# Sixteen-head attention in units of two heads and one tile: masked product read from PSUM, sums on TensorE, fewer warm matmuls, new turn lists

## The chip, the cores and the metric

The kernel runs on all 8 cores of one Trainium2 chip, each with two of the 16 sequences. The metric is the device time of the slowest core, in microseconds.

## What is computed

A decoder of six stages, each followed by a residual sum and a layer norm, on x of 16 x 256 x 128 (a core holds B = 2 sequences of S = 256 tokens, D = 128): A local-window and latent attention; B three iterations of slot attention with a GRU over a context of 1601 rows; C a sixteen-head attention with switched value and output projections; D a selective state-space scan; E a cross attention of 8 heads over 1857 keys; F a switched feed-forward layer. The change is in stage C, whose reference is:

```python
q = jnp.einsum('btc,hdc->bhtd', x, Wq); k = jnp.einsum('btc,hdc->bhtd', x, Wk)
w, sel = jax.lax.top_k(jnp.einsum('btc,hec->bthe', x, Ws), 2)
mix_v = jnp.einsum('bthk,bthke->bthe', sigmoid(w), one_hot(sel, 8))
v = jnp.einsum('bthe,bted->bhtd', mix_v, jnp.einsum('btc,edc->bted', x, Wv))
probs = softmax(jnp.einsum('bhid,bhjd->bhij', q * DH ** -0.5, k), axis=-1)
attn = jnp.einsum('bhij,bhjd->bihd', probs, v)
_, sel_o = jax.lax.top_k(jnp.einsum('btc,hec->bthe', x, Wd), 2)
res = jnp.einsum('bthe,bthd,efd->bthf', one_hot(sel_o, 8).sum(axis=3), attn, Wo)
return res.sum(axis=2)
```

with H = 16 heads of DH = 64 and 8 experts. So each token's head outputs are added into eight sums of 64 numbers, one for each expert, by a mask of 8 x 16 zeros and ones (`z.w`), and the 512 numbers go through one matmul with Wo.

## The kernel before

Each stage of each sequence is written as four generators, one for each engine (`c_tensor` L1314, `c_vector` L1466, `c_scalar` L1520, `c_pool` L1570 and their like for the other stages). A `yield` ends a step. `weave` (L74) writes one engine's instructions by a list of turns in `TURNS` (L26), which a planner made: `p3` writes the next three steps of the first sequence, `q2` two of the second, `w4` four warm matmuls (`warm_tensor`, L1382: a 128x128 product of the identity into a spare half of PSUM bank 3, which nobody reads), `h` and `k` the late context of the two sequences, `s` the setup. Every engine then runs its list in order, and waits on semaphores that count named marks. The second sequence is ahead of the first from stage B on, until D; in E the first one is ahead.

Stage C before, for each sequence: an xT transpose, matmuls for the gates, the value projections and for queries and keys (L1337); on the vector engine twelve selection steps (`c_pick`, L1391) that end in the output mask `z.w` and, with the gate, in the mixing weights `z.mix` (L1482). GpSimd multiplies mixing weights and projections in eight products of 128x2048 (L1584), and the vector engine sums each over the experts into `z.v` (L1428), which holds eight heads at a time. Then come the heads, one after the other over both token tiles: scores of a pair of heads (L1349, TensorE, in banks 0 and 1), negated row maxima (L1491, vector), exponentials with row sums (L1548, ACT), four transposes into bank 2 (L1360), a copy to SBUF (L1556, ACT), four output matmuls into bank 2 (L1368), the reciprocal of the row sums (L1503, vector), and two scaled copies into `z.att` (L1561, ACT). The transposes of the next head wait for those copies, since they write bank 2. When eight heads are there, the masked sums follow: products of 128x2048 by GpSimd (L1600, six a sequence) or the vector engine (L1464, two a sequence), their sums over eight heads on the vector engine (L1450, eight a sequence), an addition of the two halves (L1459), four transposes a tile (L1374), a copy, and the output projection (L1379). The layer norm of every stage is `norm_vector_1`, `norm_scalar` and `norm_vector_2` (L529 to L576).

Stage D (`d_vector`, L1688) makes products from PSUM (L1781, L1799) and scans (L1790) on the vector engine. Stage E works in keys (L1902), values (L1918), scores (L1955), transposes (L1970) and products (L1984) on TensorE, with maxima on the vector engine (L2084) and exponentials on ACT (L2177).

Of the kernel before, what the change touches and what calls it, by code (L numbers as in the profile page):

```python
# [20 lines left out]
KEEP_WARM = (456, 0)  # L21
# [22 lines left out]
    "vector":  # L44
# [24 lines left out]
    "pool":  # L69
        "p2 q2 h1 k1 p1 q1 p1 q1 p1 q1 p1 q1 p1 q1 p2 q2 h2 k2 q6 p6 q3 p2 q3 p4 q2 p2",  # L70
}

# [41 lines left out]
def build(nc, w, out, known):  # L115
# [4 lines left out]
    with ctx:  # L120
# [365 lines left out]
        def sequence(seq):  # L486
# [827 lines left out]
            def c_tensor(pe):  # L1314
# [25 lines left out]
                for n in range(CH + 1):  # L1340
# [11 lines left out]
                    if n >= 1:  # L1352
# [3 lines left out]
                        if h:  # L1356
                            pe.wait_ge(*at(f"C.att{h - 1}"))
# [1125 lines left out]
```

## Time and profile before

| | us |
|---|---|
| median of 3 runs (831.93 to 835.25) | 832.52 |
| the profiled execution, its own time | 830.59 |
| its span on core 0, the slowest (others 820.6 to 828.3) | 828.7 |
| TensorE busy (share of the span) | 730.5 (88%) |
| vector engine busy | 585.4 (71%) |
| ACT busy | 368.0 (44%) |
| GpSimd busy | 166.6 (20%) |
| granted TensorE clock, mean over the span | 0.929 |

The busy times are averages over six stages with different limits: what a change is worth is read from the stretch in which it lies and from the wait that ends last there. A busy TensorE is not TensorE at its peak, since matmuls are pipelined.
### The profile page before, as it was taken

The page shows a single profiled execution, that of the slowest core. Times are in us where ns is not written, and L with a number is a line of the kernel's source. Part 1 is how long each engine was busy: PE and PEld are TensorE (multiplying, and loading weights), DVE is VectorE, ACT ScalarE, POOL GpSimd, SP SyncE. Part 2 cuts the span into 40 slices and gives each one's busy share as a digit, 9 for nine tenths or more (in the row PEclk, how much of TensorE's full clock was granted, in tenths as well). Part 3 has the DMA queues.
Part 4 walks back from the last instruction along what each step waited for, and adds up shares of the span by engine and source line. Part 5 has one row for each costly group of instructions (what it writes and reads, how often), then busy time and mean ns, then how long its engine had stood idle before and what let it go on. Part 6 is the DMA issues. An engine that isn't in the chain of part 4 may idle for free.

```text
span 828.7 us, 13102 instructions; the slowest of 8 cores (820.6 to 828.7 us)
## 1 busy us (share of the span) xinstructions
PE 730.5 (88%) x5056; PEld 555.9 (67%) x5056; DVE 585.4 (71%) x1244; ACT 368.0 (44%) x887; POOL 166.6 (20%) x78
## 2 busy tenths in 40 slices
PE   4779999989989799997768798999999999999974
PEld 3546687978868588987766565456666666676641
DVE  5687668475679976789989999975455455453287
ACT  1214446565661456852113532145545546546510
POOL 2113332000006669898600000000000000000000
PEclk9786959999999899999799899999999999999985
DMA  5750000000000000000000000000000000000000
GB/s 139 176 121 1 2 1 1 1 1 1 1 1 1 0 2 2 1 1 2 1 0 2 1 1 0 1 1 1 1 2 1 2 1 1 2 1 2 1 1 13
DMA packets 20922, 10.10 MB, mean 12 GB/s; under 512 B 5806, under 2 KB 20604, under 8 KB 20860
## 3 DMA queue, kind: packets, MB, share of 16 engines
q1 hardware_dynamic: 20860, 9.26, 4.8%
q8 instruction: 40, 0.66, 0.4%
q14 instruction: 22, 0.18, 0.1%
HBM read 9.00 MB, written 0.26 MB: 11 GB/s over the span
## 4 chain that ended last, share of the span: by engine, by line
PE 57%; DVE 26%; ACT 7%; issue 5%; POOL 4%; SPq 1%; DMA 0%; DVEq 0%; ACTq 0%; POOLq 0%
PE ps L1970 7%; PE ps L1984 7%; PE ps L1955 7%; PE ps L1918 3%; PE ps L999 3%; PE ps L1902 3%; DVE area L1790 3%; PE ps L990 3%; POOL area L1600 3%; PE ps L635 3%; DVE area L1464 3%; PE ps L718 2%; DVE area L1428 2%; DVE area L1450 2%; DVE area L1781 2%
## 5 line engine op out<-in xcount | busy, mean ns | idle before, releaser
L2084 DVE CUSTOM_DVE_ANT_0 area<-ps,area 128x512 f32<-128x512 f32 (+1 forms) x128 | 81.1, 683 | 55.7 <-PE ps L1955 55.7
L1388 PE MATMUL ps<-ident 128*128 128x128 f32 x912 | 119.1, 282 | 0.0
L1388 PEld LDWEIGHTS ps<-ident 128*128 128x128 f32 x912 | 113.1, 198 | 3.9 <-issue 2.9
L2186 ACT ACTIVATE area<-ps 128x512 f32<-128x512 f32 (+1 forms) x128 | 69.6, 568 | 103.0 <-PE ps L1970 102.8
L1584 POOL TENSOR_TENSOR area<-area 128x2048 f32<-128x2048 f32 x16 | 71.5, 4518 | 138.3 <-DVE area L1482 135.7
L1970 PEld LDWEIGHTS ps<-ident,area 128*128 128x128 f32 (+1 forms) x480 | 52.5, 141 | 46.3 <-issue 25.1
L1970 PE MATMUL ps<-ident,area 128*128 128x128 f32 (+1 forms) x480 | 72.4, 282 | 3.5 <-ACT area L2177 2.3
L1984 PE MATMUL ps<-area 128*64 128x128 f32 (+1 forms) x960 | 71.4, 281 | 0.1
L1955 PE MATMUL ps<-area 64*128 64x512 f32 (+1 forms) x256 | 61.5, 584 | 0.0
L1600 POOL TENSOR_TENSOR area<-area 128x2048 f32<-128x2048 f32 x12 | 57.7, 4888 | 13.4 <-ACT area L1561 9.7
L1984 PEld LDWEIGHTS ps<-area 128*64 128x64 f32 (+1 forms) x960 | 50.9, 136 | 13.8 <-issue 12.5
L2177 ACT ACTIVATE area<-area 128x1857 f32<-128x1857 f32 x32 | 58.7, 1836 | 0.5 <-DVE area L2129 0.3
L1244 ACT ACTIVATE area<-ps,area 128x256 f32<-128x256 f32 (+1 forms) x78 | 36.1, 472 | 20.9 <-DVE area L1190 20.6
L1548 ACT ACTIVATE c_prob<-ps,area 128x256 f32<-128x256 f32 x64 | 29.9, 478 | 33.9 <-DVE area L1491 33.9
L1826 ACT ACTIVATE area<-area,d_A 128x255 f32<-128x255 f32 x64 | 26.9, 495 | 39.4 <-DVE area L1790 37.5
L999 PEld LDWEIGHTS ps<-area 128*128 128x128 f32 (+1 forms) x312 | 40.1, 191 | 4.2 <-DVE area L1182 1.9
L999 PE MATMUL ps<-area 128*128 128x129 f32 (+1 forms) x312 | 41.5, 276 | 0.9 <-DVE area L1182 0.9
L1450 DVE TENSOR_REDUCE area<-area 128x256 f32<-128x2048 f32 x16 | 35.9, 2275 | 7.0 <-POOL area L1600 6.9
L990 PE MATMUL ps<-area 128*128 128x256 f32 (+1 forms) x156 | 39.3, 381 | 1.3 <-ACT area L1244 0.9
L1428 DVE TENSOR_REDUCE area<-area 128x256 f32<-128x2048 f32 x16 | 36.3, 2277 | 2.5 <-POOL area L1584 2.4
L1929 DVE COPY area<-ps 128x512 f32<-128x512 f32 (+2 forms) x30 | 16.2, 556 | 29.2 <-PE ps L1918 29.1
L936 POOL TENSOR_TENSOR area<-area 96x1024 f32<-96x1024 f32 (+1 forms) x12 | 21.0, 1751 | 78.5 <-DVE area L746 78.5
(349 smaller groups left out, 1392.0 us busy)
## 6 DMA issues: line engine op xcount, KB each, us to landing
area<-in_ctx SPq DMA_DIRECT2D x4, 768.0 KB
kvT<-in_L_ffn_Wq SPq DMA_DIRECT2D x1, 512.0 KB, 5.3
kvT<-in_L_ffn_Wk SPq DMA_DIRECT2D x1, 512.0 KB, 5.7
e_wkv<-in_L_xattn_w_kv SPq DMA_DIRECT2D x1, 512.0 KB, 4.8
f_we<-in_L_ffn_We SPq DMA_DIRECT2D x1, 512.0 KB
e_mask<-in_mask_BxS_bf SPq DMA_DIRECT2D x2, 200.1 KB, 7.8
X<-in_x SPq DMA_DIRECT2D x2, 128.0 KB, 3.5
kvT<-in_L_ffn_Wv SPq DMA_DIRECT2D x1, 256.0 KB, 6.1
```

The costliest lines, as they stand in the source:

```text
L990: o = pe.matmul(B_SCORES[g % 2][0:rows(m), S * (m % 2):S * (m % 2) + S], z.pT[:, P * m:P * m + rows(m)], z.qk, start=True, stop=True)
L999: o = pe.matmul(pa[:, 1, S * j:S * j + P + 1], z.att[0:rows(m), m % B_RING, P * j:P * j + P], z.pw[0:rows(m), m % B_RING, :], start=m == 0 ...
L1388: pe.matmul(ph[:, S:S + P], ident[:, :], ident[:, :], start=True, stop=True)
L1428: mark(v, "vector", v.tensor_reduce(z.v[:, i, 4 * (j % 2):4 * (j % 2) + 4, :], z.e[m % 2].rearrange("p (h d e) -> p h d e", h=4, e=CE), AX ...
L1584: mark(g, "pool", g.tensor_tensor(z.e[n % 2].rearrange("p (h d e) -> p h d e", h=4, e=CE), over(z.mix[:, i, 4 * j:4 * j + 4, :].unsqueeze( ...
L1600: mark(g, "pool", g.tensor_tensor(to, weights, heads, ALU.mult), f"C.prodo{n}")
L1955: m = pe.matmul(pf[:, r, 0:hi - lo], SE.qT[64 * r:64 * r + 64, p, P * i:P * i + P], SE.kT[64 * r:64 * r + 64, lo:hi], start=True, stop=True)
L1970: m = pe.transpose(ph[0:erows(t), P * (2 * (t % 2) + r):P * (2 * (t % 2) + r) + P], SE.s[n % 2][:, r, P * t:P * t + erows(t)], ident[:, :])
L1984: m = pe.matmul(pf[64 * r:64 * r + 64, 2, P * i:P * i + P], SE.v[0:erows(t), t, 64 * r:64 * r + 64], SE.pT[g % E_RING][0:erows(t), t % 2, ...
L2084: mark(v, "vector", v.tensor_tensor_reduce(out=z.s[n % 2][:, r, lo:hi], in0=pf[:, r, 0:hi - lo], in1=z.neg[:, lo:hi], scale=1.0, scalar=z. ...
L2177: mark(a, "scalar", a.activation(z.s[n % 2][:, r, :], z.s[n % 2][:, r, :], ACT.Exp, bias=z.nmx[:, n, r:r + 1], accum_out=z.rs[:, n, r:r + ...
L2186: mark(a, "scalar", a.activation(z.pT[g % E_RING][0:q, 0:len(t), :, :].rearrange("p t r q -> p (t r q)"), ph[0:q, 0:2 * P * len(t)], ACT.C ...
```

## The change

- A unit of stage C is two heads of one 128-token tile (`CU` = 16 units a sequence, the first eight for tile 0), in place of one head of both tiles. Scores, maxima, exponentials, transposes, copy and output matmuls keep their number and their sizes.
- The scaled copies into `z.att` are gone. The vector engine scales the mask of the two heads by the reciprocals of the row sums (`C.wn`, 128x16, all in SBUF) and multiplies the result with the two heads' outputs read from bank 2 (`C.prod`, 128x1024). The products of GpSimd (L1600), L1464, the sums L1450 and the additions L1459 are gone.
- TensorE adds the products up and turns them at the same time: eight matmuls a unit, with the product as weights and the identity as moving operand, all eight units of a tile into bank 3, after one matmul with a row of zeros over the whole bank. ACT copies the bank to SBUF once a tile. The four transposes a tile (L1374) are gone.
- The next unit's transposes wait for `C.prod`, in place of the scaled copies. The values of a sequence are all kept, so the eighth value sum is needed by the seventh unit, where it was needed by the thirteenth head.
- The warm matmuls are 245 in place of 456, and the turn lists of all engines are new: cut here, but for the stretch of TensorE's list that holds stage C.

```diff
-KEEP_WARM = (456, 0)
+KEEP_WARM = (245, 0)
...
     "tensor":
...
+        "p1 w4 q9 p1 q4 p1 q1 w3 q1 w12 p2 w4 p1 q2 p1 w2 p1 w1 p3 q1 p1 q2 p1 q1 p1 q1 p1 q1 p1 q1 p1 q1 p1 q1 p1 q1 p1 "
+        "q1 p1 w3 p1 w20 q1 w4 q2 w6 q2 w4 q1 w8 p2 q2 w10 q2 w6 q2 w3 q1 w8 p1 w6 q2 w4 p1 q2 p1 q2 p3 q1 p2 q2 p2 w4 q2 "
+        "p1 q3 w7 q4 w16 q3 w2 p1 w4 p2 q4 p2 q3 p1 q2 p2 q2 p2 q3 p2 q3 p1 q3 p4 q4 p3 q1 p2 q1 p4 q1 p1 q1 p7 q2 p2 q1 "
+        "p7 q3 p2 q3 p5 q3 p1 q3 p4 q3 p3 q2 w8 q3 p1 w2 q2 p1 q2 w3 p1 w8 q1 p1 q4 w1 q2 w2 p2 w1 q2 p1 w16 p3 q2 p3 w4 "
...
     "pool":
-        "p2 q2 h1 k1 p1 q1 p1 q1 p1 q1 p1 q1 p1 q1 p2 q2 h2 k2 q6 p6 q3 p2 q3 p4 q2 p2",
+        "p2 q2 h1 k1 p1 q1 p1 q1 p1 q1 p1 q1 p1 q1 p2 q2 h2 k2 q8 p8",
...
+        CU = CP * TT
+        CQ = CU // TT
...
+        zero_row = sb("zero_row", [1, P], BF16)
...
+            g.memset(zero_row[:, :], 0.0).then_inc(s_pool, 1)
...
+                for n in range(CU + 1):
+                    if n < CU and n % 2 == 0:
+                        yield
+                        pe.wait_ge(*at(f"C.exp{n - 1}" if n else f"C.qk{C_QK - 1}"))
+                        i, g = divmod(n // 2, 4)
+                        for c in range(2):
                             for r in range(2):
+                                m = pe.matmul(pc[:, r, S * c:S * c + S], z.q[64 * r:64 * r + 64, 2 * g + c, P * i:P * i + P],
+                                              z.k[64 * r:64 * r + 64, 2 * g + c, :], start=True, stop=True)
                         m.then_inc(*done("tensor", f"C.s_p{n}"))
                     if n >= 1:
+                        u = n - 1
+                        i, g, r = u // CQ, u % CQ // 2, u % 2
+                        yield
+                        pe.wait_ge(*at(f"C.exp{u}"))
+                        if u:
+                            pe.wait_ge(*at(f"C.prod{u - 1}"))
+                        for c in range(2):
                             for j in range(TT):
+                                m = pe.transpose(pc[:, 2, S * c + P * j:S * c + P * j + P], cp_[u % 2][:, c, P * j:P * j + P], ident[:, :])
+                        m.then_inc(*done("tensor", f"C.pT_p{u}"))
+                        if u:
+                            yield
+                            c_sums(pe, u - 1)
+                        yield
+                        if i == 0 and r == 0:
+                            pe.wait_ge(*at(f"C.v{2 * g + 1}"))
+                        pe.wait_ge(*at(f"C.pT{u}"))
+                        for c in range(2):
+                            for j in range(TT):
+                                m = pe.matmul(pc[:, 2, CD * c:CD * c + CD], ct_[u % 2][:, c, P * j:P * j + P], z.v[:, j, 4 * g + 2 * c + r, :], start=j == 0, stop=j == TT - 1)
+                        m.then_inc(*done("tensor", f"C.o_p{u}"))
+                yield
+                c_sums(pe, CU - 1)
...
+            def c_sums(pe, u):
+
+                z = SC_
+                k = u % CQ
+                if u == 0:
+                    pe.wait_ge(*at("H.f3"))
+                    pe.wait_ge(*at("setup.sel0"))
+                elif k == 0:
+                    pe.wait_ge(*at("C.gT0"))
+                if k == 0:
+                    pe.matmul(ph[:, :], zero_row[:, :], d_sel[0:1, 0:4, :].rearrange("p s q -> p (s q)"), start=True, stop=False)
+                pe.wait_ge(*at(f"C.prod{u}"))
+                for r in range(2):
+                    for c in range(4):
+                        m = pe.matmul(ph[:, P * c:P * c + P], z.prod[u % 2][:, r, 2 * c:2 * c + 2, :].rearrange("p e d -> p (e d)"), ident[:, :],
+                                      start=False, stop=k == CQ - 1 and r == 1 and c == 3)
+                m.then_inc(*done("tensor", f"C.sum_p{u}"))
...
+            def c_prod_vector(v, u):
 
                 z = SC_
+                v.wait_ge(*at(f"C.o_p{u}"))
+                v.wait_ge(*at(f"C.wn{u}"))
...
+                mark(v, "vector", v.tensor_tensor(z.prod[u % 2], over(z.wn[:, u % 2, :, :].unsqueeze(3), [P, 2, CE, CD]),
+                                                  over(pc[:, 2, 0:P].rearrange("p (c d) -> p c d", c=2).unsqueeze(2), [P, 2, CE, CD]), ALU.mult), f"C.prod{u}")
...
+                for n in range(CU + 1):
+                    if n < CU:
+                        yield
+                        c_max_vector(v, n)
+                    if n >= 1:
+                        u = n - 1
+                        i, h = u // CQ, 4 * (u % CQ // 2) + u % 2
+                        yield
+                        v.wait_ge(*at(f"C.exp{u}"))
+                        mark(v, "vector", v.reciprocal(z.rs[:, u, :], z.rs[:, u, :]), f"C.rs{u}")
+                        yield
+                        v.wait_ge(*at(f"C.rs{u}"))
+                        mark(v, "vector", v.tensor_tensor(z.wn[:, u % 2, :, :], z.w[:, i, :, h:h + 3:2].rearrange("p e c -> p c e"),
+                                                          over(z.rs[:, u, :].unsqueeze(2), [P, 2, CE]), ALU.mult), f"C.wn{u}")
+                        yield
+                        c_prod_vector(v, u)
+                        if n + 1 < CQ:
                             yield
+                            c_v_vector(v, n + 1)
```

## Rows read from the trace of the kernel before

**Rows 1.** stretches of the profile: busy us (instructions) of each engine, granted clock, DMA
```profile
256.00:430.00 174.00, 148.59 (x1147) 135.29 (x1144) 148.21 (x138) 73.52 (x244) 129.20 (x28) 0.94 0.00 1
430.00:538.00 108.00, 91.18 (x482) 62.22 (x482) 103.88 (x183) 34.11 (x81) 0.00 (x0) 0.95 0.00 1
538.00:790.00 252.00, 248.30 (x2080) 166.31 (x2076) 129.03 (x391) 136.48 (x218) 0.00 (x0) 1.00 0.01 1
...
380.00:400.00 20.00, 13.84 (x104) 13.27 (x104) 19.97 (x8) 3.64 (x12) 10.50 (x3) 0.84 0.00 1
```

**Rows 2.** groups of DVE instructions from 256 to 538: count | busy us, mean ns | idle before
```profile
L1428 DVE TENSOR_REDUCE area<-area 128x256 f32<-128x2048 f32 x16 | 36.3, 2277 | 2.5 <-POOL area L1584 2.4
L1450 DVE TENSOR_REDUCE area<-area 128x256 f32<-128x2048 f32 x16 | 35.9, 2275 | 7.0 <-POOL area L1600 6.9
L1464 DVE TENSOR_TENSOR area<-area 128x2048 f32<-128x2048 f32 x4 | 23.7, 5944 | 0.0
L1491 DVE TENSOR_REDUCE area<-ps 128x2 f32<-128x512 f32 x32 | 21.6, 677 | 10.0 <-PE ps L1349 9.8
```

**Rows 3.** timeline of DVE and of POOL in stage C: start, us, instruction
```profile
255.83 0.43 DVE L1482 TENSOR_TENSOR area<-area 128x256 f32<-128x256 f32 x1
256.37 4.46 DVE L529 SCALAR_TENSOR_TENSOR lnt<-lnt 128x2 f32<-128x2 f32 x1
...
256.33 17.84 POOL L1584 TENSOR_TENSOR area<-area 128x2048 f32<-128x2048 f32 x4 [124.10 <-DVE area L1482]
...
380.03 12.63 DVE L1464 TENSOR_TENSOR area<-area 128x2048 f32<-128x2048 f32 x1
```

**Rows 4.** timeline of DVE and of POOL in stage A
```profile
25.34 2.00 DVE L810 TENSOR_TENSOR area<-ps,a_lmask 128x512 f32<-128x512 f32 x3
...
25.50 1.47 POOL L936 TENSOR_TENSOR area<-area 96x768 f32<-96x768 f32 x1 [0.38 <-DVE area L746]
```

**Rows 5.** the expert product of stage F, line 2290: duration ns, min/median/max
```profile
L2290 DVE TENSOR_TENSOR area<-ps,area x4: 1194/1214/1226, 799.9 to 819.2; 128x1024 f32<-128x1024 f32 x4
```

**Rows 6.** timeline of TensorE in stage C, output matmuls back to back
```profile
324.47 1.90 PE L1368 MATMUL ps<-area 128*128 128x64 f32 x16
```

**Rows 7.** groups of TensorE matmuls from 256 to 431
```profile
L1388 PE MATMUL ps<-ident 128*128 128x128 f32 x556 | 73.7, 285 | 0.0
L1368 PE MATMUL ps<-area 128*128 128x64 f32 x256 | 33.9, 279 | 1.3 <-ACT area L1556 1.2
L1360 PE MATMUL ps<-ident,c_prob 128*128 128x128 f32 x128 | 20.5, 289 | 8.6 <-ACT area L1561 6.9 <-ACT c_prob L1548 1.6
L1349 PE MATMUL ps<-area 64*128 64x256 f32 x124 | 17.6, 401 | 0.0
```

**Rows 8.** stage E: groups of matmuls from 538 to 790; timeline at its start
```profile
L1970 PE MATMUL ps<-ident,area 128*128 128x128 f32 (+1 forms) x480 | 72.4, 282 | 3.5 <-ACT area L2177 2.3 <-ACT area L2186 0.8
L1984 PE MATMUL ps<-area 128*64 128x128 f32 (+1 forms) x960 | 71.4, 281 | 0.1
L1955 PE MATMUL ps<-area 64*128 64x512 f32 (+1 forms) x256 | 61.5, 584 | 0.0
L1918 PE MATMUL ps<-e_wkv,kvT 128*128 128x128 f32 (+1 forms) x240 | 33.5, 284 | 0.0
L1902 PE MATMUL ps<-kvT,e_wkv 128*128 128x512 f32 (+1 forms) x54 | 26.1, 565 | 0.0
...
527.88 0.60 DVE L576 TENSOR_SCALAR X<-res,lnt 128x128 f32<-128x128 f32 x2
...
537.51 1.13 PE L1955 MATMUL ps<-area 64*128 64x512 f32 x4
```

**Rows 9.** timeline of DVE: the last operation of a slot iteration, L1157
```profile
213.73 0.42 DVE L1157 TENSOR_TENSOR area<-area 128x256 f32<-128x256 f32 x1
...
233.83 0.40 DVE L1157 TENSOR_TENSOR area<-area 128x256 f32<-128x256 f32 x1
...
250.07 0.42 DVE L1157 TENSOR_TENSOR area<-area 128x256 f32<-128x256 f32 x1
```

More of the change, by code:

```diff
@@ L1348, in c_tensor @@
                             for r in range(2):
-                                m = pe.matmul(pc[:, r, S * i:S * i + S], z.q[64 * r:64 * r + 64, n // 2, P * i:P * i + P],
-                                              z.k[64 * r:64 * r + 64, n // 2, :], start=True, stop=True)
+                                m = pe.matmul(pc[:, r, S * c:S * c + S], z.q[64 * r:64 * r + 64, 2 * g + c, P * i:P * i + P],
+                                              z.k[64 * r:64 * r + 64, 2 * g + c, :], start=True, stop=True)
@@ L1367, in c_tensor @@
+                        for c in range(2):
                             for j in range(TT):
-                                m = pe.matmul(pc[:, 2, CD * i:CD * i + CD], ct_[h % 2][:, j, P * i:P * i + P], z.v[:, j, h % 8, :], start=j == 0, stop=j == TT - 1)
-                        m.then_inc(*done("tensor", f"C.o_p{h}"))
+                                m = pe.matmul(pc[:, 2, CD * c:CD * c + CD], ct_[u % 2][:, c, P * j:P * j + P], z.v[:, j, 4 * g + 2 * c + r, :], start=j == 0, stop=j == TT - 1)
@@ L1370, in c_tensor @@
+                        m.then_inc(*done("tensor", f"C.o_p{u}"))
+                yield
+                c_sums(pe, CU - 1)
                 for i in range(TT):
-                    yield
-                    pe.wait_ge(*at(f"C.add{i}"))
-                    for c in range(4):
-                        m = pe.transpose(pc[:, i, P * c:P * c + P], z.g[:, i, 2 * c:2 * c + 2, :], ident[:, :])
-                    m.then_inc(*done("tensor", f"C.gT_p{i}"))
                     yield
@@ L1378, in c_tensor @@
                     for c in range(4):
-                        m = pe.matmul(pc[:, 2, P * i:P * i + P], z.gT[:, i, c, :], c_woT[:, c, :], start=c == 0, stop=c == 3)
+                        m = pe.matmul(pc[:, 0, P * i:P * i + P], z.gT[:, i, c, :], c_woT[:, c, :], start=c == 0, stop=c == 3)
                 m.then_inc(*done("tensor", "C.y_p"))
+            def c_sums(pe, u):
[14 more added lines that the diff above has]
+                m.then_inc(*done("tensor", f"C.sum_p{u}"))
             def warm_tensor(pe):
@@ L1461, in c_prod_vector @@
-            def c_prod_vector(v, n):
-                to, weights, heads = c_prod_operands(n)
-                mark(v, "vector", v.tensor_tensor(to, weights, heads, ALU.mult), f"C.prodo{n}")
+                v.wait_ge(*at(f"C.o_p{u}"))
+                v.wait_ge(*at(f"C.wn{u}"))
+                if u == 1:
+                    v.wait_ge(*at("H.f3"))
+                if u >= 2:
+                    v.wait_ge(*at(f"C.sum_p{u - 2}"))
+                mark(v, "vector", v.tensor_tensor(z.prod[u % 2], over(z.wn[:, u % 2, :, :].unsqueeze(3), [P, 2, CE, CD]),
+                                                  over(pc[:, 2, 0:P].rearrange("p (c d) -> p c d", c=2).unsqueeze(2), [P, 2, CE, CD]), ALU.mult), f"C.prod{u}")
@@ L1514, in c_vector @@
                 yield
                 v.wait_ge(*at("C.y_p"))
-                yield from norm_vector_1(v, "C", pc[:, 2, 0:S].rearrange("p (i d) -> p i d", i=TT), X)
+                yield from norm_vector_1(v, "C", pc[:, 0, 0:S].rearrange("p (i d) -> p i d", i=TT), X)
                 yield
@@ L1540, in c_scalar @@
                     mark(a, "scalar", a.activation(dst[:, m - m % 2:m - m % 2 + 2, :].rearrange("p a b -> p (a b)"), pc[:, m % 3, :], ACT.Copy), f"C.qk{m}")
-                for n in range(CH + 1):
-                    if n < CH:
+                yield
+                for n in range(CU + 1):
+                    if n < CU:
                         yield
@@ L1546, in c_scalar @@
                             a.wait_ge(*at(f"C.pT_p{n - 2}"))
-                        for i in range(TT):
-                            m = a.activation(cp_[n % 2][:, i, :], pc[:, n % 2, S * i:S * i + S], ACT.Exp, bias=z.mx[:, n, i:i + 1], accum_out=z.rs[:, n, i:i + 1])
-                            mark(a, "scalar", m, f"C.exp{n}" if i == TT - 1 else f"C.expa{n}")
+                        for c in range(2):
+                            m = a.activation(cp_[n % 2][:, c, :], pc[:, n % 2, S * c:S * c + S], ACT.Exp, bias=z.mx[:, n, c:c + 1], accum_out=z.rs[:, n, c:c + 1])
+                            mark(a, "scalar", m, f"C.exp{n}" if c == 1 else f"C.expa{n}")
@@ L1559, in c_scalar @@
-                        a.wait_ge(*at(f"C.rs{h}"))
-                        for i in range(TT):
-                            m = a.activation(z.att[:, i, :, h], pc[:, 2, CD * i:CD * i + CD], ACT.Copy, scale=z.rs[:, h, i:i + 1])
-                            mark(a, "scalar", m, f"C.att{h}" if i == TT - 1 else f"C.atta{h}")
-                for i in range(TT):
-                    yield
-                    a.wait_ge(*at(f"C.gT_p{i}"))
-                    mark(a, "scalar", a.activation(z.gT[:, i, :, :].rearrange("p c q -> p (c q)"), pc[:, i, :], ACT.Copy), f"C.gT{i}")
+                        a.wait_ge(*at(f"C.pT_p{u}"))
@@ L1567, in c_scalar, with c_turned_scalar @@
+                        if u >= 2:
+                            a.wait_ge(*at(f"C.o_p{u - 2}"))
+                        mark(a, "scalar", a.activation(ct_[u % 2][:, :, :].rearrange("p j i -> p (j i)"), pc[:, 2, :], ACT.Copy), f"C.pT{u}")
+                        if u == CQ:
+                            yield
+                            c_turned_scalar(a, 0)
+                yield
+                c_turned_scalar(a, 1)
                 yield
                 yield from norm_scalar(a, "C")
+            def c_turned_scalar(a, i):
+                a.wait_ge(*at(f"C.sum_p{CQ * i + CQ - 1}"))
+                a.wait_ge(*at("C.v7"))
+                mark(a, "scalar", a.activation(SC_.gT[:, i, :, :].rearrange("p c q -> p (c q)"), ph[:, :], ACT.Copy), f"C.gT{i}")
```

125 lines of the change are left out of this document (20 added, 105 removed), and 73 rows, old and new, of the table TURNS.

## The prediction

> **What bounds the kernel now.** I read the stretches first, then the groups of instructions by engine in the stretch that the change rewrites, then the timelines there.
>
> Times are from the start of the profiled execution (span 828.7 us, own time 830.59, 1.93 below the median of 832.52; I count against the span and move the median by the same amount). C is the sixteen-head attention, D the recurrent scan behind it, E the cross attention. Stage C fills 256 to 430, D of both sequences runs to about 538, then E to 790 [rows 1]. In E TensorE is busy 248.3 of 252 us at full clock: E is matmul-bound. In D the vector engine is busy 103.9 of 108. In C no single engine is full: DVE 148.2 of 174, TensorE 148.6, but 73.7 of that are warm matmuls [rows 7], ACT 73.5, GpSimd 129.2. Of the DVE time there, 35.9 us are the sums of the masked output (L1450) and 23.7 us four products (L1464) [rows 2].
>
> What the reader must see next is a wait between DVE and GpSimd. While GpSimd multiplies (four products end to end in 17.84 us, 4.46 each), a DVE operation on 128x2 elements took 4.46 us, and one L1464 12.63 [rows 3]. All of these read SBUF alone. DVE operations with one input in PSUM ran at full speed beside GpSimd: three L810 in 2.00 us, across a GpSimd operation from 25.50 to 26.97 [rows 4]. The reductions, 2.27 us each under products all the time, did not wait either [rows 2].
>
> The Trainium skill states this as a rule (SBUF — State Buffer, "Who interferes with whom"): a DVE instruction with two SBUF inputs contends with a GpSimd instruction that reads SBUF, one with at most one SBUF input doesn't. It speaks against this change, which adds 32 tiny two-input operations; the trace agrees, with 4.46 us. Without such waits the sum below would end some 30 us earlier, as the second rival has it.
>
> **The change, part by part.** p is the first sequence, q the second, as in the turn lists. A unit is now two heads of one 128-token tile; there are 16 a sequence, 32 in all.
>
> Removed. GpSimd: the 12 output products; its 16 value products (4.46 us each, 71 us) stay. DVE: L1450 (35.9), L1464 (23.7) and four short adds. ACT: 64 scaled copies; its ACT time was hidden, being busy 73.5 of 174. TensorE: 16 transposes, and 211 of 456 warm matmuls.
>
> Added on DVE: 32 products from PSUM of 1024 elements. The nearest row is the expert product, same size and sources, 1.21 us [rows 5]: 39 us. It is so near that I take it. Bounds: 0.67 us, a PSUM product of half the size [rows 4], and 1.35, two maxima over 512 elements of PSUM [rows 2]. Also 32 weight scalings of 16 elements, 0.16 us alone and up to 4.5 under a product. So DVE work alone is 60 us less and 44 more: about 16 us saved. That isn't the main effect.
>
> Added on TensorE: 8 float32 matmuls a unit for the sums, two passes each. A pass costs 0.11 us: 16 output passes back to back last 1.90, of which the last one's own 0.28 is latency [rows 6]. So 16 passes take 1.8 us. With four transposes (20.5/32 = 0.64 with gaps, 0.5 without), eight output passes (33.9/32 = 1.06, or 0.9) and scores (17.6/31 = 0.57) [rows 7] a unit comes to 3.8 us. 32 units are 122 us of matmul work where 72 stood (20.5+33.9+17.6), in place of the 73.7 us of warm ones. The two zero-row matmuls are a microsecond. The other setup additions lie ahead of the first load's end and cost nothing; if that cover were gone, one memset of a row, under 0.3 us.
>
> The turns. I counted the new lists out by hand against the parts' steps. In stage C they place 115 of the 245 warm matmuls, all while q alone has units or p makes its first; 55 stand before, 75 in D and E. None is left where both are in full course. And the two sequences drift apart. Before, q led by 16.2 us at the end of the slot stage (233.83 against 250.07), and an iteration is 36.3 us (213.73 to 250.07) [rows 9]. Now q's last update stands right behind p's one before the last: a lead of some 33 us. The same work shared otherwise puts q 8.5 us earlier: q's mixing weights (L1482), at 255.8 before [rows 3], come at 247. And q's D now stands between p's units, q's E between p's D.
>
> From there, by the DVE order of the new list:
> - 247, to p's mixing weights: +70. q's first two value sums end at 4.5+2.3 and 9.0+2.3 us. Then each unit's value sum is followed by two-input operations of p's tail or the scaling, and one of these sits out the running 4.46 us product; the next product starts only after the next sum: 4.5 + 4.2 of free DVE work = 8.7 us a unit, four times. With p's selection (8 us) and three more units, 70.
> - p's weights to q's end of C: +67. Three scalings wait for products (21 us in all till both are in course), then TensorE is the bound, 11 units at 3.8 = 41, less what of them runs before, 40, and 6 for copy, projection and normalisation.
> - q's D beside p's last 11 units: DVE 11x1.21 + 11 maxima and scalings at 0.85 + two value sums 4.5 + norm 2 + q's D 47 (half of 103.9 less 9 of E) = 76, +4 for hand-offs: +80. TensorE has 11x3.8 = 42 there and q's D, which is under 40 (both D's, with their warm matmuls, 91.2 in 108 [rows 1]): nearly full too.
> - p's D: 47 + q's E operations on DVE 15 + 12 us of chain waits, now that no other D fills them: +74.
> So p leaves D at 247+70+67+80+74 = 538.
>
> From D's end to the first scores of E took 9.0 us (528.5 to 537.5) [rows 8], so p's scores start at 547, where the first sequence's started at 537.5. But q is then ahead in E. The list has, before p's first scores, of q's: 8 score chunks, 8 key chunks, 4 value chunks, 8 transpose groups, 7 product groups. At 61.5/64, 26.1/27, 33.5/30, 72.4/128 and 71.4/128 us each [rows 8], with 1.9 for the queries, that is 7.7+7.7+4.5+4.5+3.9+1.9 = 30.2 us; the groups sum to 274 where the engine was busy 248 [rows 1], so 27.4 us of time. In a matmul-bound stage this is gained whole. The end comes at 547 + (828.7 - 537.5) - 27.4 = 810.8. The tail of the later sequence is as before.
>
> Some of q's E work will stand in p's way in order on TensorE and DVE, and 70 warm matmuls (two passes each, 0.22 us, 16 us) lie between D's; the list sets them where it expects TensorE idle, and I take 1.5 us for both. Result: span 812.3, 16.4 us less, and the median at 816.1.
>
> The break-even is p leaving D at 556: 828.7 - 27.4 of head start.
>
> **Rivals.**
> 1. Hand-offs (slower). In each unit transposes, sums, output and the product all use one PSUM bank in turn: the transposes of the next unit wait for DVE's product, and DVE's product may wait behind a scaling that waits for GpSimd. TensorE, in order, stands. For it: TensorE already stood 6.9 us ahead of the transposes for the bank's last reader [rows 7]. Against: the other sequence's 0.9 to 1.8 us fill it. It decides from 0.6 us more a unit over some 27 units (16 us); at 1.2 us a unit the end is 816+32 = 848.
> 2. The DVE-GpSimd waits don't come, as the small operations slip between products, or TensorE hides them: 22 us in the first phase and 8 in the second go: 816-30 = 786, and with half of them 800.
> 3. The clock. Its granted share was 0.84 in 380 to 400, so part of that stretch at the lower level of 1.2 GHz, with TensorE busy 13.8 of 20 us [rows 1]. Where p's units thin out it may fall likewise. A tenth of the 147 us of phases two and three, where TensorE is nearly the bound, at half speed adds 8 to 14: 824 to 830.
> 4. The change doesn't free what it says: DVE is as full as before (76+62 us of the last two phases are unchanged work), and q's head start only delays p's D by as much as it gains in E: 832, no change. For it: DVE-bound D with E's maxima between its scans.
>
> **How the numbers follow.** Forecast 0.45 at 816.1; rival 2 0.18 (800); rival 3 0.10, of which 0.07 still faster; rival 4 0.10; rival 1 0.17. A measurement can tell about 0.5% (4 us) from no change. Faster by more, below 828.4: 0.45+0.18+0.07 = 0.70. Within: 0.10+0.03 = 0.13. Slower: 0.17. Range: the PSUM product's bounds are 32x0.54 = 17 less and 32x0.14 = 4 more, about half of it on the path; with rival 2's half case at 800 the low end is 796; the high end takes in rivals 3 and 4 and the first third of rival 1: 838.
>
> **What would show it.** GpSimd ends for good near 375 and carries only 16 products. The 32 scalings have a mean far over 0.16 us, the maximum near 4.5. The 32 PSUM products are 1.21 us each, with no wait in them. C of q ends near 384, p's D near 538; q's first E scores stand some 40 us before p's. TensorE in E stays over 98% busy. I am wrong if p leaves D after 556, if the granted clock falls below 0.9 between 320 and 470, or if the sums' passes are over 0.12 us.

## The result, and the profile after

The changed kernel takes 822.59 us (median of 4 runs, 819.51 to 824.39) where the kernel before takes 832.22: a ratio of 0.9875, 95% interval 0.9854 to 0.9895. It is faster by 9.6 us. The forecast was 816.1, with a range of 796 to 838. The sign and the range held, and 6.5 us of the gain did not come. The execution that was profiled took 824.39 us with a span of 822.4, on core 6.

The cores first: span and mean granted TensorE clock of each core of the changed kernel.

```profile
core 0: 816.6 us, clock 0.952
...
core 4: 812.1 us, clock 0.960
...
core 6: 822.4 us, clock 0.941
```

The time is that of the slowest core, and that is not the same core as before. Core 0, whose rows the prediction used, went from 828.7 to 816.6, 12.1 us less, and the median of the eight from 826.7 to 816.8, 9.9 us less. A core's number says little: core 4 is the fastest here, with 812.1, and the slowest of the next execution, with 822.2. The slowest span of the four executions was 822.4, 822.2, 819.0 and 817.5.

The stretches of core 6: length, busy us (instructions) of TensorE, its weight loads, DVE, ACT and GpSimd, granted clock, DMA share, GB/s. The bounds are ends of stages: q's and p's mixing weights, the end of q's C, of p's C, and p's first scores. They answer to [rows 1].

```profile
250.00:322.00 72.00, 67.59 (x489) 60.80 (x488) 64.89 (x77) 26.23 (x70) 35.80 (x9) 0.95 0.00 1
322.00:388.00 66.00, 61.71 (x526) 57.61 (x525) 59.41 (x74) 23.02 (x75) 35.65 (x8) 1.00 0.00 1
388.00:470.00 82.00, 68.24 (x446) 54.10 (x446) 69.51 (x117) 31.02 (x85) 0.00 (x0) 0.96 0.00 1
470.00:556.00 86.00, 78.08 (x439) 50.35 (x437) 73.94 (x163) 31.12 (x67) 0.00 (x0) 1.00 0.00 1
556.00:775.00 219.00, 215.17 (x1827) 144.43 (x1826) 105.76 (x310) 119.87 (x187) 0.00 (x0) 1.00 0.01 1
```

Where both sequences are in C (322 to 388), TensorE is busy 61.7 and DVE 59.4 of 66 us, so both rows are nearly full. But a row counts an instruction that stands and waits as busy: 14 us of DVE's 59.4 are its weight scalings (L1495) waiting, 16.7 us for 14 of them that take 0.17 each otherwise. In E TensorE is busy 215.17 of 219 us, 98.3%.

The groups of DVE instructions from 250 to 556, for [rows 2]: count | busy us, mean ns | idle time before them, and what ended it.

```profile
L1460 DVE TENSOR_TENSOR area<-area,ps 128x1024 f32<-128x1024 f32 x32 | 38.6, 1214 | 7.8 <-PE ps L1370 7.3
L1443 DVE TENSOR_REDUCE area<-area 128x256 f32<-128x2048 f32 x16 | 36.5, 2279 | 1.2 <-POOL area L1574 1.2
...
L1495 DVE TENSOR_TENSOR area<-area 128x16 f32<-128x16 f32 x32 | 27.1, 853 | 0.1
L1449 DVE TENSOR_REDUCE area<-ps 128x2 f32<-128x512 f32 x32 | 21.6, 680 | 0.0
```

The products cost what [rows 5] said, 1.21 us. The 32 scalings (L1495) have a mean of 853 ns, a median of 172 and a maximum of 4026: some 22 us of this row is waiting. The instructions that GpSimd's products hold up are shown with e1 below. The sums' passes, 16 back to back on TensorE, and GpSimd's last product:

```profile
372.77 1.95 PE L1395 MATMUL ps<-ident,area 128*128 128x128 f32 x16
```

```profile
365.77 4.50 POOL L1574 TENSOR_TENSOR area<-area 128x2048 f32<-128x2048 f32 x1 [5.62 <-DVE area L1443]
```

With 0.28 us for the last, a pass is 1.67/15 = 0.11 us. GpSimd is free from 370.3, forecast near 375.

The start of stage E on TensorE: q's first scores, and p's.

```profile
489.02 1.13 PE L1931 MATMUL ps<-area 64*128 64x512 f32 x4 [0.72 <-ACT area L1887]
...
555.18 1.13 PE L1931 MATMUL ps<-area 64*128 64x512 f32 x4
```

q starts E 66 us ahead of p, where in the kernel before p started it first, at 537.5 [rows 8]. Ends of the stages in us, read off the timelines:

| | forecast | core 0 | core 6 |
|---|---|---|---|
| q's mixing weights | 247 | 247.3 | 249.6 |
| p's mixing weights | 317 | 319.1 | 321.8 |
| q's C | 384 | 385.9 | 388.5 |
| p's C | 464 | 465.6 | 469.8 |
| p's D | 538 | 540.4 | 544.6 |
| p's first scores, start | 547 | 550.9 | 555.2 |
| end of the span | 812.3 | 816.6 | 822.4 |

### The profile page after: what moved, and what is told of

Its sections match the earlier page's. It is cut to its first block and busy times, and to the rows that moved or that the text cites. A ratio compares the mean times of both kernels' runs of the same rounds, so it can differ in the third digit from the quotient of the medians.

```text
span 822.4 us, 13214 instructions; the slowest of 8 cores (812.1 to 822.4 us)
## 1 busy us (share of the span) xinstructions
PE 736.6 (90%) x5134; PEld 560.1 (68%) x5134; DVE 576.1 (70%) x1284; ACT 354.7 (43%) x823; POOL 109.2 (13%) x67
## 5 line engine op out<-in xcount | busy, mean ns | idle before, releaser
L1574 POOL TENSOR_TENSOR area<-area 128x2048 f32<-128x2048 f32 x16 | 71.7, 4499 | 174.8 <-DVE area L1479 135.4
L1395 PE MATMUL ps<-ident,area 128*128 128x128 f32 x512 | 65.1, 282 | 2.9 <-DVE area L1460 2.9
L1405 PE MATMUL ps<-ident 128*128 128x128 f32 x490 | 64.3, 281 | 0.5 <-ACT kvT L1867 0.5
L1395 PEld LDWEIGHTS ps<-ident,area 128*128 128x128 f32 x512 | 61.7, 198 | 4.3 <-DVE area L1460 3.4
L1405 PEld LDWEIGHTS ps<-ident 128*128 128x128 f32 x490 | 60.8, 195 | 4.6 <-issue 2.7
L1537 ACT ACTIVATE c_prob<-ps,area 128x256 f32<-128x256 f32 x64 | 29.7, 469 | 73.8 <-DVE area L1449 73.8
L1460 DVE TENSOR_TENSOR area<-area,ps 128x1024 f32<-128x1024 f32 x32 | 38.6, 1214 | 7.8 <-PE ps L1370 7.3
L1802 ACT ACTIVATE area<-area,d_A 128x255 f32<-128x255 f32 x64 | 27.1, 495 | 32.7 <-DVE area L1766 31.2
L1190 DVE TENSOR_REDUCE area<-ps 128x2 f32<-128x512 f32 (+1 forms) x42 | 27.2, 651 | 16.0 <-PE ps L990 15.4
L1443 DVE TENSOR_REDUCE area<-area 128x256 f32<-128x2048 f32 x16 | 36.5, 2279 | 1.2 <-POOL area L1574 1.2
```

The costliest lines, as they stand in the source:

```text
L1395: m = pe.matmul(ph[:, P * c:P * c + P], z.prod[u % 2][:, r, 2 * c:2 * c + 2, :].rearrange("p e d -> p (e d)"), ident[:, :], start=False, s ...
L1405: pe.matmul(ph[:, S:S + P], ident[:, :], ident[:, :], start=True, stop=True)
L1460: mark(v, "vector", v.tensor_tensor(z.prod[u % 2], over(z.wn[:, u % 2, :, :].unsqueeze(3), [P, 2, CE, CD]), over(pc[:, 2, 0:P].rearrange(" ...
L1574: mark(g, "pool", g.tensor_tensor(z.e[n % 2].rearrange("p (h d e) -> p h d e", h=4, e=CE), over(z.mix[:, i, 4 * j:4 * j + 4, :].unsqueeze( ...
```

## The experiments

The theory: the gain is stage E's head start, got by a skew, that is by letting q run a whole stage ahead of p; within C the DVE-GpSimd waits and TensorE's new work set the pace. The rivals: the DVE waits cost nothing, or hand-offs or the clock decide. Ratios are against the kernel before; the change itself has 0.9875. Stage times in the text are those of the slowest core, unless a core is named.

**e1: no scaling, the product straight from PSUM.**

```diff
-v.wait_ge(*at(f"C.wn{u}"))
+v.wait_ge(*at(f"C.rs{u}"))
-v.tensor_tensor(z.prod[u % 2], over(z.wn[...]), over(pc[:, 2, 0:P]...), ALU.mult)
+for c in range(2):
+    v.scalar_tensor_tensor(out=z.prod[u % 2][:, c, :, :], in0=over(pc[:, 2, CD * c:CD * c + CD].unsqueeze(1), [P, CE, CD]),
+                           scalar=z.rs[:, u, c:c + 1], in1=over(z.w[:, i, :, h + 2 * c:h + 2 * c + 1], [P, CE, CD]), op0=ALU.mult, op1=ALU.mult)
...
-v.wait_ge(*at(f"C.rs{u}"))
-v.tensor_tensor(z.wn[...], z.w[...], over(z.rs[...]), ALU.mult)
```

> The edit takes C.wn out (32 on a core, 27.1 us of VectorE's row in the changed kernel, mean 853 ns where 160 would be work alone) and makes the product of a unit as two operations that read PSUM, a per-partition scalar and the mask, so only one operand tensor lies in SBUF. Theory A (VectorE's waits for GpSimd are what the weights' normalization costs, and they lie on the path of stage C): no operation of that kind over 0.8 us mean any more, the row is 22 to 26 us shorter, and stage C of the two sequences ends 6 to 14 us earlier in all; the kernel comes to 0.970 to 0.980 of the kernel before, against 0.9875 for the change as it is. Theory B (TensorE's row is the bound there, being busy 61.7 of 66.0 us from 322 to 388 and 67.6 of 72.0 us from 250 to 322): the waits go from VectorE's row but the stage ends at most 4 us earlier, and the ratio stays at 0.984 to 0.989.

Measured: 822.53 us, 0.9878 (0.9863 to 0.9894): nothing gained, as theory B says. The waits of the scalings did go. DVE from 250 to 556 in e1, core 5:

```profile
L1462 DVE SCALAR_TENSOR_TENSOR area<-ps,area 128x512 f32<-128x512 f32 x64 | 44.7, 743 | 18.0 <-PE ps L1370 17.6
```

The product row is 44.7 for 38.6 and the scalings' 27.1 us are gone, so these rows are 21 us shorter, and DVE's idle time ahead of the product rose from 7.8 to 18.0 us. Timelines of DVE show what happened from 263 to 294. The change, core 6, with GpSimd's products of the same time ahead of it:

```profile
249.72 17.84 POOL L1574 TENSOR_TENSOR area<-area 128x2048 f32<-128x2048 f32 x4 [116.15 <-DVE area L1479]
271.53 4.62 POOL L1574 TENSOR_TENSOR area<-area 128x2048 f32<-128x2048 f32 x1 [3.98 <-DVE area L1443]
281.06 4.49 POOL L1574 TENSOR_TENSOR area<-area 128x2048 f32<-128x2048 f32 x1 [4.91 <-DVE area L1443]
289.31 4.48 POOL L1574 TENSOR_TENSOR area<-area 128x2048 f32<-128x2048 f32 x1 [3.77 <-DVE area L1443]
```

```profile
263.64 3.95 DVE L1495 TENSOR_TENSOR area<-area 128x16 f32<-128x16 f32 x1
267.51 0.28 DVE L1147 TENSOR_SCALAR area<-area 128x256 f32<-128x256 f32 x1
267.71 1.21 DVE L1460 TENSOR_TENSOR area<-area,ps 128x1024 f32<-128x1024 f32 x1
...
272.31 4.12 DVE L1157 TENSOR_TENSOR area<-area 128x256 f32<-128x256 f32 x1
...
282.16 3.41 DVE L552 TENSOR_SCALAR lnt<-lnt 128x2 f32<-128x2 f32 x1
...
289.82 3.99 DVE L535 SCALAR_TENSOR_TENSOR lnt<-lnt 128x2 f32<-128x2 f32 x1
```

And e1, core 5:

```profile
265.08 2.56 DVE L1147 TENSOR_SCALAR area<-area 128x256 f32<-128x256 f32 x1 [1.54 <-ACT area L1234]
267.57 1.39 DVE L1462 SCALAR_TENSOR_TENSOR area<-ps,area 128x512 f32<-128x512 f32 x2
...
272.35 4.11 DVE L1157 TENSOR_TENSOR area<-area 128x256 f32<-128x256 f32 x1
...
282.09 3.41 DVE L552 TENSOR_SCALAR lnt<-lnt 128x2 f32<-128x2 f32 x1
...
289.67 3.99 DVE L535 SCALAR_TENSOR_TENSOR lnt<-lnt 128x2 f32<-128x2 f32 x1
```

In the change each of the four long instructions ends within 0.3 us of the end of a product: 267.59 (product 267.56), 276.43 (276.15), 285.57 (285.55) and 293.81 (293.79). In e1 the first wait was handed to the next instruction (L1147: 0.28 becomes 2.56, and it ends at 267.64, where it ended at 267.79). The other three belong to p's own update and norm, which e1 leaves alone. p's weights come at 321.9 for 321.8.

**e2: TensorE's sums halved.** It leaves out the second row of each unit's sums.

```diff
-for r in range(2):
+for r in range(1):
```

> Leaves out the sums over the second of each unit's two rows of products (8 of the 16 passes of TensorE become 4 of 8 per row: 4 passes a unit for 8, 128 fewer on a core at 0.12 us each are 16 us of TensorE's row), so the output of the attention is not the reference's; everything else stays. Theory A (VectorE with its waits sets the pace of stage C): under 3 us of the whole, 0.984 to 0.989 of the kernel before. Theory B (TensorE's row sets it): 8 to 16 us less than the change, 0.968 to 0.978.

Measured: 821.76 us, 0.9864 (0.9845 to 0.9883): theory A. Removing TensorE work alone gives under 3 us too, 0.8 us by the medians.

**e5: both edits at once.**

> The two edits of e1_stt and e2_halfsum together: no weights' normalization and the product straight from PSUM, and the sums over the second row of each unit left out (so the attention's output is not the reference's). Each alone moved the end of the second sequence's stage C against the end of the first's weights by little: 66.7 us in the change, 64.0 and 64.8 with one edit. Theory A (in 322 to 388 VectorE's row and TensorE's are filled about evenly, so that each edit alone runs into the other engine): together that stretch comes to 55 to 61 us, and the kernel to 0.974 to 0.983 of the kernel before. Theory B (a chain of hand-offs from unit to unit, or GpSimd's 8 products of 4.5 us, sets the stretch): 63 us or more, and the kernel at 0.984 or over.

Measured: 823.0 us, 0.9872 (0.9838 to 0.9905): both theories missed. The stretch behaved as A said: from p's weights to the end of q's C 66.7 us in the change, 64.0 in e1, 64.8 in e2, and 60.5 (core 1) and 59.2 (core 0) here. The rows from 322 to 388 agree. In e1 (core 5) DVE's falls and TensorE's is nearly full; in e2 (core 5) it is the other way round.

```profile
322.00:388.00 66.00, 63.28 (x536) 58.79 (x535) 48.94 (x78) 23.42 (x75) 35.86 (x8) 1.00 0.00 1
322.00:388.00 66.00, 55.05 (x417) 49.45 (x416) 62.98 (x77) 22.73 (x74) 34.97 (x8) 0.94 0.00 1
```

So TensorE and DVE, its waits counted in, are balanced there, and one alone gives 2 to 3 us of the stretch. But the kernel gained nothing, and the cores of e5 say why:

```profile
core 0: 810.7 us, clock 0.942
core 1: 821.8 us, clock 0.920
...
core 6: 806.4 us, clock 0.948
```

Seven cores came in at 806.4 to 811.6. Core 1 has this stretch in p's C:

```profile
388.00:470.00 82.00, 68.09 (x344) 50.04 (x342) 67.08 (x113) 29.53 (x80) 0.00 (x0) 0.82 0.00 1
```

The clock is 0.82 where the change has 0.96 to 0.98, and core 0 of e5 0.92. p's C took 86.3 us from the end of q's on core 1 and 81.0 on core 0, for 79.7 to 81.3 on the cores of the change. Of the 11.1 us between these two cores, 2.4 were there before q's weights, 1.3 came in q's C, 5.3 in this stretch and 2.0 behind it. So seven cores kept about 6 us of the gain, and the kernel's time is that of the eighth, which lost it mostly where its clock was low.

**e3: no head start in E.** Turns of TensorE's list (DVE's and ACT's likewise):

```diff
-q4 w1 q2 w2 p2 w1 q2 p1 w16 p3 q2 p3 w4 q2 w10 p3 q1 w1 p3 w14 q2 p3 q3 p2 q2 w5 p2 q1 p1 q2 p4 q10
+w3 p2 w1 p1 w16 p6 w14 p3 w1 p3 w14 p5 w5 p4 q26 p3 q10
```

> The second sequence's turns of stage E that the plan gives ahead of the end of the first sequence's stage D (26 of TensorE, 21 of VectorE, 15 of ScalarE) are held until that stage has ended; no work is left out. Theory A (the head start in stage E is worth its TensorE work, 27 us in the sum): 22 to 30 us slower than the change, 1.014 to 1.024 of the kernel before, with the stretch from the first sequence's first scores to the end about 290 us for 266. Theory B (what is started early is only shifted and stage E is paced by something else, as the hand-offs of a head): under 10 us slower, below 1.000.

Measured: 852.52 us, 1.024 (1.0221 to 1.0258), 29.9 us slower than the change: theory A in size. Its detail missed: from p's first scores to the end is still 267 us. On core 2 p leaves D at 537.5, 7 us earlier, but its first scores start at 583.05, since q's 26 turns now stand ahead of them: 45.5 us for 10.5 in the change. Those 35 us, less the 6.4 that p's D is shorter (68.4 for 74.8), are what the change gains by running q's turns in the holes of p's D.

**e4: no warm matmuls between q's B and p's C.** 115 are left out; the excerpt holds 82 of them.

```diff
-p1 w3 p1 w20 q1 w4 q2 w6 q2 w4 q1 w8 p2 q2 w10 q2 w6 q2 w3 q1 w8 p1 w6 q2 w4 p1 q2
+p2 q6 p2 q7 p1 q2 p1 q2
```

> The 115 matmuls on the unit matrix that the plan puts between the second sequence's B stage and the first sequence's C (about 15 us of TensorE's row, 250 to 322) are left out; the other 130 stay, and no work of the reference is touched. Theory A (they only fill holes, the granted clock would stay at 0.95 or over without them): within 2 us of the change, 0.984 to 0.990. Theory B (they hold the clock): the granted clock falls under 0.85 in 250 to 322 and the stretch is longer by 5 to 25 us, 0.994 to 1.02. Theory C (they take TensorE's time from the first sequence's B): 4 to 12 us faster than the change, 0.973 to 0.983.

Measured: 823.05 us, 0.9887 (0.9868 to 0.9906). The kernel is as theory A says; the clock is not. Core 1:

```profile
250.00:322.00 72.00, 54.16 (x317) 45.10 (x316) 64.79 (x77) 25.92 (x69) 34.95 (x9) 0.81 0.00 1
```

It fell to 0.81, for 0.95 in the change on core 6, and p's weights still came 72.8 us after q's (72.2 in the change). TensorE had the slack: busy 54 of 72 us even so.

**e8: no warm matmuls after q's C.** 75 are left out; the excerpt holds 55 of them.

```diff
-p3 q2 w8 q3 p1 w2 q2 p1 q2 w3 p1 w8 q1 p1 q4 w1 q2 w2 p2 w1 q2 p1 w16 p3 q2 p3 w4 q2 w10 p3
+p3 q5 p1 q2 p1 q2 p1 q1 p1 q6 p2 q2 p4 q2 p3 q2 p3
```

> The 75 matmuls on the unit matrix (about 10 us of TensorE's row) that the plan puts after the second sequence's stage C are left out; the other 170 stay, and no work of the reference is touched. Theory A (they fill holes in which VectorE paces stage D, and the granted clock stays at 0.95 or over): within 2 us of the change, 0.984 to 0.990. Theory B (they hold the clock): below 0.9 in 430 to 556, 5 us or more slower than the change. Theory C (they stand in the way of stage D's and E's matmuls): 3 to 8 us faster.

Measured: 830.45 us, 0.9969 (0.9955 to 0.9984), 7.9 us slower than the change: theory B. Core 6:

```profile
470.00:556.00 86.00, 67.26 (x264) 34.09 (x264) 69.56 (x148) 27.85 (x61) 0.00 (x0) 0.86 0.00 1
```

The clock is 0.86 for 1.00, so part of the stretch ran at the lower level, 1.2 GHz, with TensorE busy 67.3 of 86 us for 78.1. p's D took 82.1 us from the end of its C, for 74.8. No work of the reference changed, so the lower clock is what is left to explain it; that matmuls lie on the chains of p's D and q's E here, and not in e4's stretch, is argued and not traced. The same kind of filler is worth nothing in one stage and 8 us in another. Whether more fillers than the 245 would gain was not tried.

**e12: each product made twice**, the second after the first.

```diff
+mark(v, "vector", v.tensor_tensor(z.prod[u % 2], ...the same...), f"C.prodx{u}")
+v.wait_ge(*at(f"C.prodx{u}"))
 mark(v, "vector", v.tensor_tensor(z.prod[u % 2], ...), f"C.prod{u}")
```

> The product of every unit is made twice, the second over the first and waiting for it, so each of the 32 units of a core has 1.21 us more of VectorE's row between the end of its TensorE product and its sums (38.7 us in all); nothing is left out. Theory A (VectorE's row and TensorE's fill stage C about evenly, so that taking work from VectorE gave nothing and adding it costs almost all of itself): 20 to 38 us slower than the change, 1.012 to 1.033 of the kernel before, which is what the prediction's slower rival would look like. Theory B (VectorE has room, its idle time of 7 us in 66 and 12 us in 82 takes most of it): under 20 us slower, below 1.012.

Measured: 878.12 us, 1.0555 (1.0531 to 1.0579), 55.5 us slower than the change. Neither theory: it costs 1.4 times the work added. Against core 0 of the change, core 0 here has 8.8 us more from q's weights to p's, 18.6 more to the end of q's C and 25.5 more to the end of p's. The last two stretches:

```profile
322.00:417.00 95.00, 75.83 (x585) 69.36 (x583) 88.11 (x107) 26.58 (x86) 35.85 (x8) 0.95 0.00 1
417.00:522.00 105.00, 79.51 (x443) 64.28 (x444) 81.17 (x125) 31.12 (x85) 0.00 (x0) 0.84 0.00 1
```

DVE is busy 88.1 of 95 us in the first stretch. In the second TensorE is busy 79.5 of 105 us and its clock is 0.84. 16 passes of the sums there:

```profile
447.13 2.98 PE L1395 MATMUL ps<-ident,area 128*128 128x128 f32 x16
```

They take 2.98 us for 1.95. How much of the 55.5 us is the added work, how much clock and how much hand-off was not separated.

**e6 and e7: the orders exchanged**, each kernel's turns from 200 us on put at the times that the other kernel's stages have. All turn lists change, and nothing else; e6 is the change's work in the old order, e7 the reverse.

> The changed kernel's instructions, all of them, with the turns of the two sequences merged as in the kernel before: the first sequence's turns ahead of the weights and stage C are given early again, both stages C run side by side to the end, and both stages D after them; no turn of stage E comes while the other sequence is in stage D. Theory A (the gain is the plan's: the skew gives TensorE stage E's matmuls beside the first sequence's stage D): 10 to 25 us slower than the change, 1.000 to 1.018 of the kernel before. Theory B (the gain is the cheaper work of stage C, which any order would have given): within 5 us of the change, 0.982 to 0.994.

> The kernel before, all of its instructions (its 456 matmuls on the unit matrix among them), with the turns merged in the order of the change: the second sequence's stages C and D ahead of the first's, and its stage E begun beside the first's stage D. Theory A (the plan alone gives the gain and the stage's new form little): 0.980 to 0.995 of the kernel before. Theory B (in the old form the 64 products and sums on GpSimd and the 556 matmuls within the stage take the place that the skew wants, so the first sequence's C ends 10 us or more later than in the change): 0.995 to 1.015.

Measured: 925.86 us, 1.1122 (1.1102 to 1.1141), and 955.66, 1.1475 (1.1456 to 1.1495). All theories missed, and the runs decide nothing on the change: stage E, which neither edits, took longer too (from p's first scores to the end 337 us in e6, 302 in e7, 267 in the change). Where these lists lose over 100 us was not traced.

**e9 to e11: the orders exchanged by a rule.** From 255 us on an engine takes, of the turns ready first, the one that the given order has first. An excerpt of the vector engine's list, e9 (preferring the change's order) and e10 (the old one):

```diff
-q14 p2 q2 p1 q4 p2 q2 p2 q2 p1 q2 p3 q1 p1 q1 p1 q4 p1 q1
+q17 p3 q4 p2 q1 p2 q2 p1 q2 p3 q1 p2 q3 p2 q2 p5 q5 p5 q5
```

```diff
-q14 p2 q2 p1 q4 p2 q2 p2 q2 p1 q2 p3 q1 p1 q1 p1 q4 p1 q1
+q17 p6 q2 p2 q6 p3 q2 p2 q1 p5 q1 p4 q1 p5 q2 p1 q1 p3 q1
```

> The changed kernel's instructions, none left out, with the turns from 255 us on ordered anew: an engine takes, of the turns that could start first by the durations of the trace, the one that the change's own order has first. It is the control for the next two, which are ordered by the same rule. In e6_oldorder and e7_neworder turns were put by time alone, and waits in the middle of a turn cost about 100 us, so those two tell nothing of the change. Theory A (the order that the change carries is near what this rule can find): within 6 us of the change, 0.980 to 0.995 of the kernel before. Theory B (the change's order leaves time that a ready-first order takes): 8 us or more faster, 0.965 to 0.978. A list of the durations by this rule says 12 us faster.

> The changed kernel's instructions, ordered by the rule of e9_new_new but with the turns preferred as the kernel before has them: stages C of both sequences side by side, then stages D side by side, and no skew. Theory A (the skew, with stage E's head start, is what the change gains): at least 10 us slower than e9_new_new, and about the kernel before, 0.992 to 1.005. Theory B (the cheaper work of stage C is the gain, in any order): within 5 us of e9_new_new, 0.975 to 0.990. The list of durations says 13 us slower than e9_new_new.

> The kernel before, its instructions all kept (products and sums of stage C on GpSimd, 456 matmuls on the unit matrix), ordered by the rule of e9_new_new with the turns preferred as the change has them: the second sequence ahead by a whole stage, its stage E begun beside the first's D. Theory A (the order alone gives most of the gain): 0.985 to 0.995 of the kernel before, and within 6 us of e9_new_new. Theory B (the old form of stage C doesn't bear the skew): 0.998 or over. The list of durations says 10 us slower than e9_new_new.

Measured: e9 841.05 us, 1.0089 (1.0073 to 1.0104); e10 865.07, 1.0377 (1.0361 to 1.0394); e11 884.76, 1.0645 (1.0578 to 1.0711). e9 missed both theories: the rule costs 18.5 us against the order that the change carries, where a sum of the durations by this rule had promised 12 less. That sum had no GpSimd waits and no clock, and on core 3 the clock is 0.86 from 250 to 322, where the change has 0.95. By the same rule the order without the skew is 24.0 us slower than the one with it. That is theory A of e10 in the difference; its range against the kernel before, up to 1.005, was missed with 1.0377. The old form of the stage in the new order is 43.7 us slower than the new form: theory B of e11. In e11 core 6 shows:

```profile
388.00:470.00 82.00, 51.37 (x276) 40.84 (x276) 73.75 (x77) 26.64 (x79) 23.43 (x6) 0.77 0.00 1
```

DVE busy 73.8 of 82 and TensorE only 51.4, at a clock of 0.77: GpSimd still multiplies there (23.4 us), and p's C ended 98 us after q's (418.5 to 516.4), for 81 in the change. The cores of e11 split: four at a clock of 0.92 with 861.9 to 867.5 us, four at 0.88 to 0.89 with 879.2 to 883.7. Even the former are 23 us or more over e9's slowest core, 838.6. e11 carries the 456 warm matmuls of the kernel before too, so the 43.7 us are of all the old work together. The old work in the old order by this rule was not run, so the gain of the order and that of the cheaper stage cannot be told apart from these runs. Nor were the fewer warm matmuls, 245 for 456, tried alone.

## Why the prediction was right, and where it was not

- **The phases.** +70, +67, +80 and +74 were forecast. Core 0 shows 71.8, 66.8, 79.7 and 74.8 us, core 6 72.2, 66.7, 81.3 and 74.8. Each is right to 2.2 us; the sum, forecast at 291, is 293.1 on core 0 and 295.0 on core 6.
- **The reason given for +70 and +67 was half right.** For the first phase it had a product of GpSimd start every 8.7 us; on core 6 they start at 271.53, 281.06 and 289.31, as shown with e1, and at 298.12, so 8.3 to 9.5 us apart. Of the waits that it named, those of the scalings add nothing (e1) and TensorE has slack (e4). Those of p's own update and norm are left (4.12, 3.41, 3.99 us), but a run without them was not made. Nor had the 70 us a full sum: its last three units stood there without a price. For the second phase the prediction had three scalings wait 21 us and then TensorE as the bound. Removing every scaling shortened it by 2.7 us, removing 8 of 16 passes by 1.9, both by 6.2 to 7.5. So the waits and TensorE's work ran side by side and were not to be added up, and that 67 came out at 66.8 is in part luck.
- **Rival 2** priced the absence of the waits at 30 us. e1 took away the scalings' part of them, 22 us of the row, and the kernel did not move. That part of the price was wrong. What p's own waits cost was not tried, so the rival is answered only for the scalings.
- **The head start**, forecast at 27.4 us, is 29.9 us by e3, net of the 6 us that p's D loses by it; the skew by e10 is 24.0. From p's first scores to the end the forecast had 265.3 us; core 0 has 265.7. Core 0 shows the whole exchange: p leaves D at 540.4 for 528.5 (11.9 us later), its scores follow 1.5 us later still, and the rest takes 265.7 for 291.2 us (25.5 less), in all 12.1 us less. Rival 4, that the head start would be given back in D as a whole, is out. q's lead in E was forecast at 40 us and is 66: what it saves behind p's first scores was right, but it is spread thin over the holes of p's D.
- **Rival 1** was priced at 32 us for 1.2 us more a unit. It did not come: TensorE is busy 61.7 of 66 us where both sequences are in C. e12 makes each unit 1.2 us longer by added work of DVE and measured 55.5, so a slower unit does cost that way, and the price was too low by 23.5 us: it counted 27 units of 32 and no clock. What a pure wait of that length costs is not shown.
- **Rival 3**: the clock stayed at 0.96 to 1.00 from 322 to 556 on core 6, so it did not decide here. Three cores had 0.96 in p's C and took 81.3 us for it, the other five 0.98 and 79.7 to 80.0, which goes with 1.6 us. e8, e5 and e12 show that more was near: 7.9 us with the fillers gone from D.
- **Where the 6.5 us went.** The term that was mis-sized is the base of the sum: it was made for core 0 of one execution, and the metric takes the slowest of eight. Core 0 lay 2.0 us above the median core before; the slowest lies 5.6 above it now. Against the forecast span of 812.3, core 0 is 4.3 us late: 0.3 at the start, 1.8 in the first phase, 0.3 in the next three together, 1.5 from D's end to the first scores (10.5 us for the 9.0 of [rows 8]), 0.4 behind that. Core 6 adds 5.8: 2.3 before 250 us, 0.4 in the first phase, 1.6 in p's C, 1.5 in E and behind. That makes 10.1 in the profiled execution, and this one lies 1.8 us above the median, where the profiled one before lay 1.9 below its own: 10.1 - 1.8 - 1.9 = 6.4.

## What to carry to other kernels

Where two engines are about equally full, test a cost by taking work from each alone and from both: e1 and e2 gave 2.7 and 1.9 us of the stretch, e5 6.2 to 7.5. The gain that counts may be earned elsewhere: here one sequence runs a stage ahead, and its matmuls of a later, matmul-bound stage fill the holes of the other's vector-bound one. And forecast the slowest core as well as one core: add to the core that was read how far the slowest of eight lies from it, over several executions, since it is not the same core each time.

## What was not expected of the hardware

A wait for GpSimd is not tied to the instruction that shows it. With that instruction gone, the next one of its kind waited to the same moment (L1147, 0.28 us to 2.56). So the length of such a row is no measure of what removing it gives. Single-input operations wait as well: L552, 128x2 elements of SBUF with a constant, took 3.41 us under a product and 0.17 in the median of its 16. Operations with one input in PSUM did not wait. In the change, core 6, the product of a unit (L1460) ran in its usual 1.21 us in the middle of four products of GpSimd:

```profile
321.83 17.86 POOL L1574 TENSOR_TENSOR area<-area 128x2048 f32<-128x2048 f32 x4 [19.22 <-DVE area L1479]
...
328.55 1.21 DVE L1460 TENSOR_TENSOR area<-area,ps 128x1024 f32<-128x1024 f32 x1
```

The Trainium skill (SBUF — State Buffer, "Who interferes with whom") names `tensor_scalar` among the operations that can take the pair of ports shared with GpSimd; these rows agree, 3.41 and 2.56 us. The prediction's wording, two inputs in SBUF, was too narrow: the same section of the Trainium skill clears an instruction with at most one SBUF input only "outside the 2-port perf modes", and the prediction left that condition out.

The granted clock differs from core to core of one execution by about as much as an edit gives: 0.941 to 0.960 with spans of 822.4 to 812.1 us in the change, and 0.920 against 0.942 on two cores of e5. Most of the difference in span comes early: of the 10.3 us between cores 6 and 4 of the change, 6.8 are there at q's mixing weights (249.6 for 242.8 us), ahead of the stages that the change rewrites. Less TensorE work in a stage went with a lower clock: in p's C 0.88 to 0.90 in e2 and 0.82 on core 1 of e5, for 0.96 to 0.98 in the change. On that core of e5 it went with the loss of most of the time gained. Why core 1 of e5 fell to 0.82 in a stretch where core 0 kept 0.92 stays open.
